# Graph attention with feed-forward experts: edge stages without loops, and VectorE's messages made head by head

## What was changed

All loops of the edge stages are written out: each engine's program has 52 chunks one after the other, with constant offsets and constant semaphore values. GpSimd no longer copies a chunk's indices into a small ring; each gather takes its offsets directly from the array that holds them all. VectorE's message, one product of 128 x 256 with the weight broadcast over each head's features, becomes one instruction for each head (four of 64 columns in layer 0, eight of 32 in layer 1) with the weight as a scalar of each partition.

```diff
             def _(pool):
-                def gather(c, u, used=True):
-                    if used:
-                        pool.wait_ge(S("chunk_done"), c - (RING - 1))
-                        pool.sem_inc(S("slot_taken"), 1)
-                    nc.gpsimd.tensor_copy(idx[:, u, :], k.srcE[:, bass.ds(c * CH, CH)]).then_inc(S("idx"), 1)
-                    pool.wait_ge(S("idx"), c + 1)
-                    pool.sem_inc(S("idx_seen"), 1)
+                for c in range(CHUNKS):
+                    u = c % RING
+                    if c >= RING:
+                        pool.wait_ge(S("chunk_done"), c - RING + 1)
+                        pool.sem_inc(S("slot_taken"), 1)
                     for j in range(CH):
+                        row = k.srcE[:, c * CH + j:c * CH + j + 1].bitcast(U32)
                         nc.gpsimd.indirect_dma_start(
-                            g[:, u, j, :], None, k.rows,
-                            bass.IndirectOffsetOnAxis(ap=idx[:, u, j:j + 1].bitcast(U32), axis=0),
+                            g[:, u, j, :], None, k.rows, bass.IndirectOffsetOnAxis(ap=row, axis=0),
                         ).then_inc(S(f"gathered{u}"), 16)
...
-                for c in range(RING):
-                    load(c, 0, c, used=False)
-                with sp.Fori(0, CHUNKS // RING - 1) as i:
-                    for u in range(RING):
-                        load(i * RING + (RING + u), i, u)
+                for c in range(CHUNKS):
+                    load(c, c // RING, c % RING, used=c >= RING)
...
             def message_of(dve, c, u, j):
-                nc.vector.tensor_tensor(msg[:, j % NSLOT, :].rearrange("p (h d) -> p h d", h=H), g[:, u, j, 0:D].rearrange("p (h d) -> p h d", h=H),
-                                        weight(u, j).to_broadcast([P, H, DH]), ALU.mult).then_inc(S("msg_dve"), 1)
+                for h in range(H):
+                    last = nc.vector.tensor_scalar(msg[:, j % NSLOT, h * DH:(h + 1) * DH], g[:, u, j, h * DH:(h + 1) * DH],
+                                                   weight(u, j)[:, h, :], None, ALU.mult)
+                last.then_inc(S("msg_dve"), 1)
...
             def all_turns(eng, turn):
-                with eng.Fori(0, CHUNKS // RING - 1) as i:
-                    for u in range(RING):
-                        turn(place(i, u), place(i, u + 1), place(i, u + 2))
...
+                for c in range(CHUNKS):
+                    turn(place(c), place(c + 1), place(c + 2))
```

More of the change, by code:

```diff
@@ L805, in edges @@
         g = k.sb(t + "g", [P, RING, CH, W])
-        idx = k.sb(t + "idx", [P, RING, CH], I32)
         relc = k.sb(t + "relc", [P, RING, CH])
@@ L845, in _ @@
             def _(pool):
-                def gather(c, u, used=True):
-                    if used:
-                        pool.wait_ge(S("chunk_done"), c - (RING - 1))
+                for c in range(CHUNKS):
+                    u = c % RING
+                    if c >= RING:
+                        pool.wait_ge(S("chunk_done"), c - RING + 1)
                         pool.sem_inc(S("slot_taken"), 1)
-                    nc.gpsimd.tensor_copy(idx[:, u, :], k.srcE[:, bass.ds(c * CH, CH)]).then_inc(S("idx"), 1)
-                    pool.wait_ge(S("idx"), c + 1)
-                    pool.sem_inc(S("idx_seen"), 1)
                     for j in range(CH):
+                        row = k.srcE[:, c * CH + j:c * CH + j + 1].bitcast(U32)
                         nc.gpsimd.indirect_dma_start(
-                            g[:, u, j, :], None, k.rows,
-                            bass.IndirectOffsetOnAxis(ap=idx[:, u, j:j + 1].bitcast(U32), axis=0),
+                            g[:, u, j, :], None, k.rows, bass.IndirectOffsetOnAxis(ap=row, axis=0),
                         ).then_inc(S(f"gathered{u}"), 16)
-                for c in range(RING):
-                    gather(c, c, used=False)
-                with pool.Fori(0, CHUNKS // RING - 1) as i:
-                    for u in range(RING):
-                        gather(i * RING + (RING + u), u)
             def gathered(eng, c, i, u):
@@ L875, in load @@
                         skip_runtime_bounds_check_because="destinations are nodes, clamped at zero on the chip")
-                    rows = nc.sync.snap(c * CH) if not isinstance(c, int) else c * CH
+                    rows = c * CH
                     if used:
@@ L1179, in all_turns, with place @@
             def all_turns(eng, turn):
-                def place(i, u):
-                    return i * RING + u, (i + 1 if u >= RING else i) if not isinstance(i, int) else i + u // RING, u % RING
-                with eng.Fori(0, CHUNKS // RING - 1) as i:
-                    for u in range(RING):
-                        turn(place(i, u), place(i, u + 1), place(i, u + 2))
-                i = CHUNKS // RING - 1
-                for u in range(RING):
-                    turn(place(i, u), place(i, u + 1) if u + 1 < RING else None, place(i, u + 2) if u + 2 < RING else None)
+                def place(c):
+                    return (c, c // RING, c % RING) if c < CHUNKS else None
+                for c in range(CHUNKS):
+                    turn(place(c), place(c + 1), place(c + 2))
             @block.vector
```

## The program it belongs to

```python
    # layer 1, H = 8, D = 32 (layer 0: H = 4, OUT = 64, with ex / denom[dst] * dist)
    e = jax.nn.leaky_relu(a1[src] + a2[dst], negative_slope=ALPHA)
    m = jax.ops.segment_max(e, dst, num_segments=n)
    ex = jnp.exp(e - m[dst])
    s = jax.ops.segment_sum(ex, dst, num_segments=n)
    alpha = ex / s[dst]
    msg = ft[src] * alpha[:, :, None]
    out = jax.ops.segment_sum(msg, dst, num_segments=n)
```

## The kernel as it stood

| what | before |
|---|---|
| time, median of 3 runs | 3982.38 us (3975.16 to 3998.96) |
| profiled execution | 3979.13 us, span 3976.9 us |
| TensorE / VectorE / ScalarE / GpSimd busy | 3209.1 / 2704.0 / 2303.7 / 2182.3 us |
| 300 to 800 us (layer 0's edges): TensorE, VectorE, ScalarE, GpSimd busy | 465.39, 392.21, 337.97, 369.39 of 500 us |
| 2700 to 3200 us (layer 1's edges): the same | 452.48, 408.81, 421.39, 371.89 of 500 us |
| granted TensorE clock in these two stretches | 0.92, 0.92 |

### Its profile

How to read it: one execution, slowest core, us unless ns; L and a number is a source line. 1 busy time by engine, 2 the same in 40 slices (tenths; PEclk the granted TensorE clock), 3 DMA queues, 4 the chain that set the end, 5 groups by cost and what they waited for, 6 DMA issues and landing times. The chain is left out here.

```text
span 3976.9 us, 94642 instructions
## 1 busy us (share of the span) xinstructions
PE 3209.1 (81%) x23048; PEld 2405.3 (60%) x23049; DVE 2704.0 (68%) x8344; ACT 2303.7 (58%) x8770; POOL 2182.3 (55%) x2288
## 2 busy tenths in 40 slices
PE   6599989999997782999823288899989989763998
PEld 5366666666665661899822256566666666542998
DVE  5467877777777774444323277888888878786677
ACT  3366766766665211444311178888888888632665
POOL 3677777777772355333265377777777777122000
PEclk9689998999988555999966689999999999755999
DMA  7554554555542432222245455555555554132222
GB/s 173 139 130 126 131 132 126 134 133 131 129 126 79 149 102 69 82 77 79 82 116 140 119 141 144 132 137 131 137 130 139 130 140 122 46 106 85 59 68 66
DMA packets 550623, 458.95 MB, mean 115 GB/s; under 512 B 329673, under 2 KB 474203, under 8 KB 550225
## 3 DMA queue, kind: packets, MB, share of 16 engines
q0 software_dynamic: 105536, 249.16, 23.2%
q1 hardware_dynamic: 444689, 206.25, 20.0%
HBM read 378.65 MB, written 76.21 MB: 114 GB/s over the span
## 5 line engine op out<-in xcount | busy, mean ns | idle before, releaser
L1132 DVE TENSOR_TENSOR acc<-acc,ps 128x384 f32 x1664 | 902.7, 542 | 147.9 <-PE ps L1157 101.0
L855 POOL DMA_INDIRECT e1g<-rows,e1idx x832 | 836.6, 1005 | 290.3 <-issue 244.9
L1144 ACT ACTIVATE e1msg<-e1g,e1wt 128x32 f32<-128x32 f32 x4160 | 907.9, 306 | 138.4 <-PE ps L1157 121.2
L855 POOL DMA_INDIRECT e0g<-rows,e0idx x832 | 813.6, 978 | 289.4 <-issue 247.1
L1144 ACT ACTIVATE e0msg<-e0g,e0wd 128x64 f32<-128x64 f32 x2704 | 690.0, 334 | 141.9 <-PE ps L1157 121.6
L1156 PE MATMUL ps<-e0onehot,e0msg 128*128 128x128 f32 x3328 | 644.1, 321 | 60.7 <-DVE e0onehot L1103 55.6
L1156 PE MATMUL ps<-e1onehot,e1msg 128*128 128x128 f32 x3328 | 615.4, 310 | 89.0 <-DVE e1msg L1106 48.3
L1156 PEld LDWEIGHTS ps<-e1onehot,e1msg 128*128 128x128 f32 x3328 | 468.1, 203 | 210.5 <-issue 77.9
L1156 PEld LDWEIGHTS ps<-e0onehot,e0msg 128*128 128x128 f32 x3328 | 479.5, 208 | 176.3 <-issue 115.5
L1157 PE MATMUL ps<-e0onehot,e0wt 128*4 128x128 f32 x1664 | 341.7, 290 | 0.0
L1157 PE MATMUL ps<-e1onehot,e1wt 128*8 128x128 f32 x1664 | 340.4, 288 | 0.0
(11 more groups left out here) (348 smaller groups left out, 5281.7 us busy)
## 6 DMA issues: line engine op xcount, KB each, us to landing
e0relrow<-rel_rows SPq DMA_DIRECT2D x52, 512.0 KB
e1relrow<-rel_rows SPq DMA_DIRECT2D x52, 512.0 KB
ex_xs<-xs SPq DMA_DIRECT2D x56, 256.0 KB
ys<-ex_out SPq DMA_DIRECT2D x56, 256.0 KB
e0g<-rows,e0idx POOLq DMA_INDIRECT x832
e0edw<-edst SPq DMA_DIRECT2D x832, 3.0 KB
e1g<-rows,e1idx POOLq DMA_INDIRECT x832
e1edw<-edst SPq DMA_DIRECT2D x832, 6.0 KB
```

Source lines behind the costliest of these rows:

```text
L855: nc.gpsimd.indirect_dma_start(g[:, u, j, :], None, k.rows, bass.IndirectOffsetOnAxis(ap=idx[:, u, j:j + 1].bitcast(U32), axis=0),).then_i ...
L1132: nc.vector.tensor_tensor(window, window, aggr[j % NSLOT], ALU.add).then_inc(S("added"), 1)
L1144: last = nc.scalar.activation(msg[:, j % NSLOT, h * DH:(h + 1) * DH], g[:, u, j, h * DH:(h + 1) * DH], ACT.Copy, scale=weight(u, j)[:, h, :])
```

## Measured

Change in run time: +2.5%.

The changed kernel takes 4082.84 us (median of 4 runs, 4077.41 to 4087.61) against 3981.78 us for the kernel before: a ratio of 1.0247, 95% interval 1.0212 to 1.0281. It is slower by 2.5%, on the other side of the forecast of 3942 us and outside its range of 3885 to 4015 us.

What follows compares the result with a forecast made beforehand. The prediction took GpSimd's full descriptor stream to bound both edge stages, with the engines using the rows almost level. Layer 0 gains 42 us, layer 1 near zero: 3,982 - 42, about 3,942 us, range 3,885 to 4,015.

Steps and rivals of the forecast that it cites:

- Written-out loops and direct indices: Edge stages: GpSimd saves about 1.0 us a chunk, other engines about 0.8; layer 0 gains 42 us.
- the 1.1 us of a plain chunk: VectorE's idle time ahead of a chunk's first accumulation, in chunks without a jump back, put at 1.1 us.
- the 0.8 us of the jump: Jump back of the loop on VectorE: some 3 us more once in four chunks, 0.8 us a chunk.
- Layer 0's messages cost the stage nothing: Layer 0, VectorE: three messages in four instructions each add 0.5 us a chunk, for which VectorE has room.
- The price of a 32-column instruction: Layer 1, VectorE: 0.08 to 0.10 us each, eight cost 0.64 to 0.80, adding 1.9 to 2.8 us a chunk.
- What the waits absorb: Layer 1: about 2 us a chunk goes into VectorE's waits for TensorE and late gathers, leaving near zero change.
- The sum: Whole kernel: 3,982 less layer 0's 42 us, layer 1 near zero, given as about 3,942 us.
- The way to slower that was named: Layer 1's 2.8 us a chunk exposed in full, losing 104 us, about 4,044 us; slower overall given 0.23.

## Review

### Why the prediction was wrong

The main cause: VectorE's message in layer 1, made in eight short instructions with a scalar of each partition, takes 1.17 us of the engine where one broadcast product took 0.33, six times a chunk, and VectorE then paces the stage. With the broadcast product put back and all loops written out, the kernel took 3882.01 us, 2.7% faster than before; with the head-by-head message alone and the loops kept it took 4198.84 us, 5.4% slower.

- **Written-out loops and direct indices: right.** The forecast gave GpSimd about 1.0 us a chunk back for the index copy and the other engines 0.8 us for the loop's jumps, and 42 us in layer 0. Layer 0 became 42.5 us shorter. In layer 1 VectorE's idle time ahead of a chunk's first accumulation fell from 1.9 us at the mean (4.8 at most) to 1.07 (1.4 at most); before, it was 4.2 to 4.8 us once in four chunks, and 0.9 to 1.1 in the others. So both the 1.1 us of a plain chunk and the 0.8 us of the jump were as estimated. No run takes out the copy or the jumps alone, but the trace points to the copy: before, layer 0's gathers waited 41.4 us for it and 0.9 us for a buffer that VectorE freed, and from their first to their last start they went from 1112.8 to 1066.6 us, 0.9 us a chunk, with the issue time unchanged (247.1 and 247.3 us). One reading of the forecast was off without harm: it took 290.3 us ahead of layer 1's gathers as issue time, of which the row gives 244.9 to issue; 42.4 was the wait for the copy. The Trainium skill, Runtime: NRT & Kernel Launch, Instruction fetch mechanics, says that a taken branch outside the fetched window stalls for the fetch of its target. The trace agrees in so far as the long waits went with the loops; it doesn't show the fetch itself.
- **Layer 0's messages cost the stage nothing: right, though they were priced too low.** The forecast put them at 0.5 us of VectorE a chunk; four instructions took 0.65 us where the product took 0.33, so three messages cost about 1.0. With the loops written out, layer 0's stage is 1067.1 us with the message by heads and 1067.0 with the product; with loops, 1108.6 and 1109.6. The messages find room on VectorE there, 424.37 us busy of 500.
- **The price of a 32-column instruction: the step that failed.** The forecast took 0.08 to 0.10 us, an estimate set beside a copy of 128 columns (0.14 us to the next start) and the product (0.33), neither of which reads a scalar from each partition. The changed kernel's trace shows 0.147. So a message cost 0.84 us more, not 0.3 to 0.47, and a chunk 5.0 us more, not 1.9 to 2.8. With a constant instead of the weight the same eight instructions took 0.71 and 0.74 us, inside the forecast's 0.64 to 0.80, and the kernel 3910.68 us, inside its range: the mechanism was right and this term was mis-sized.
- **What the waits absorb: less than forecast.** The forecast let some 2 us a chunk vanish in VectorE's waits; 1.2 did. From 2700 to 3200 us, with 16 gathers to a chunk, the kernel with loops written out and the product passes 381 / 16 = 23.8 chunks, the changed kernel 323 / 16 = 20.2. VectorE's busy time a chunk goes from 427.82 / 23.8 = 18.0 to 462.29 / 20.2 = 22.9 us, its idle time from 3.0 to 1.9. So 4.9 us came on, 1.2 was absorbed, and 3.8 us stayed (the terms are rounded): 52 chunks give some 196 us, the 196.9 us between the two layer 1 stages. Set against the 45.2 us that the written-out loops returned there, that makes layer 1 151.7 us longer. With a constant in place of the weight 2.2 us came on and 1.5 was absorbed (464.83 us busy of 500 over 23.0 chunks).
- **The sum** came to 3,942 us where 3,982 - 42 is 3,940; the 2 us decide nothing.
- **The way to slower that was named** had 2.8 us a chunk exposed in full, since VectorE's waits would not shrink, and 4,044 us. The direction was right, not the reason: more was added than that, and part of it was still absorbed.

GpSimd's waits show the limit moving. In layer 1 from 2700 to 3200 us it was full before, and full again with the product in the written-out kernel (385.4 us busy and 114.3 of issue in 500). In the changed kernel it waited 77.3 us of 500 for VectorE to free a buffer. What the index copy gave back could not be used there. TensorE's granted clock fell as well, from 0.97 with the product in the written-out kernel to 0.88, but the waits don't put the loss down to it: VectorE waited for TensorE only 11.0 us of the 500 in the changed kernel and 28.1 with the product, while TensorE waited 51.1 us for VectorE's messages against 16.5.

### What to carry to other kernels

Before one broadcast instruction is split into several narrow ones, take the spacing of two instructions of exactly that kind, operands included, from a trace and multiply by their number. The kernel before had one of the kind, VectorE's one-hot with its scalar of each partition, 0.19 us to the next start at 128 columns:

```profile
2707.15 0.27 DVE L1103 TENSOR_SCALAR e1onehot<-iota_b,e1relc 128x128 f32<-128x128 bf16 x1
2707.34 0.41 DVE L1019 TENSOR_TENSOR_SCAN e1scan<-e1penr,e1scan 128x128 f32<-128x128 f32 x1
```

Eight of these make 1.52 us, too much for 32 columns (1.17 was measured), but a warning against 0.64 to 0.80. An engine that nearly paces a stage together with another has little room: 3.0 us of idle time a chunk took up only 1.2 of the 4.9 us added. Changes that go together should be priced apart; here one part was worth 2.7% and the other cost more than that.

### What the runs showed of the hardware

- On VectorE an instruction of 32 float32 columns in SBUF holds the engine about 0.09 us with a constant and 0.147 us with a scalar read from each partition. The latter costs 0.163 us at 64 columns (0.65 us for four), so 32 more columns add only about 0.016 us, some 0.5 ns a column. With the constant four of 64 columns took 0.41 us in layer 0, about 0.10 each, which gives much the same slope. The 256-column product with two tensors took 0.33 us.
- The Trainium skill, VectorE: DVE Perf Modes, The perf-mode tier table, puts float32 `tensor_scalar` at twice the rate of `tensor_tensor`; the slope of 0.5 ns a column against at most 1.3 for the product (0.33 us over 256, fixed cost included) fits that, without proving it. A faster rate was worth little beside the cost of eight instructions.
- The Trainium skill, Perfetto Trace Analysis, Optimizing Scalar/DVE Operations, gives about 60 ns of overhead for each VectorE instruction on SBUF and advises larger operations where the engine is saturated. The advice agrees with these runs. The fixed part, estimated as the spacing less 0.016 us for 32 columns, is about 0.07 us here with a constant (0.09 less 0.016), near the page's figure, and 0.13 us with the scalar of each partition (0.147 less 0.016), about twice it.
- TensorE's granted clock from 2700 to 3200 us, in layer 1, was 0.88 of full speed (2.4 GHz) at the mean in the changed kernel and 0.97 with the product in the written-out one. In the slower kernel TensorE was busy less (425.82 us of the stretch against 454.33) and waited more for VectorE's messages (51.1 us against 16.5).
